# Attention phase in half-batches: plain fp32 products, 32-row outputs, restacking without DRAM

## The chip, the cores and the metric

The program runs on one core of a Trainium2 chip. The metric is device microseconds of one execution, the median of the runs. The kernel before took 2718.42, 2730.94 and 2730.32 us, median 2730.32.

## What is computed

For 16 batches of 512 tokens with 512 channels, x is normalised per token and attends to a context of the same size, and the result is added to x with a gate. Then x is normalised again and goes through eight experts, of which each token takes two, at most 1280 tokens for each expert.

```python
# attention; q is projected to 16 heads of 32, summed in groups of 4 -> 4 heads; k and v have 4 heads
q_g = einsum('bsi,ihd->bshd', layernorm(x), Wq).reshape(b, s, 4, 4, 32).sum(axis=3)
k, v = einsum('bsi,ihd->bshd', ctx, Wk), einsum('bsi,ihd->bshd', ctx, Wv)
attn = softmax(where(mask, q_g @ k.T, -inf) / 32 ** 0.5)
x = x + tanh(g_xattn) * ((attn @ v).reshape(b, s, 128) @ Wo)
# experts; C = 1280 places for each of 8 experts
logits = layernorm(x) @ gate_w + gate_b                  # 512 -> 8
topk_p, topk_i = top_k(softmax(logits), 2)               # shares renormalised over the two
rank = cumsum(chosen, axis=0)                            # tokens past rank C are dropped
h = relu(xin[e] @ w1[e] + b1[e]); out = (h @ w2[e] + b2[e]) * share
x = x + tanh(g_ffn) * scatter_add(out)
```

## The kernel before

The program has two phases, one after the other: `attention_phase`, which also does the routing (the gate product, the two best experts, ranks and the table of slots), and `expert_phase`. The change touches the first alone.

The attention phase goes through 16 batches. A batch is 16 units, each one head of one 128-token tile of queries (unit u is tile u // 4, head u % 4). Each engine runs an instruction stream that is written out slot by slot: `emit(b, ...)` writes 16 slots, one for each unit of batch b, and in a slot it writes what is due there for this batch, for the batch before (`prev`) and for the next one (`nxt`). `due(slot, ..., n, first, every)` says what falls in a slot; a number above 15 means a slot of the next batch's time. The order on an engine is therefore fixed by hand, and the engines meet at semaphores. Twelve of the batches run in a loop of two batches an iteration; the others are written out around it.

In slot s TensorE makes, in this order:

- the score product of unit s (L774), from `q_stack` and `k_stack`. These hold a high and a low part of q and k on different partition groups, so that one fp32r product of 128 rows gives the product of four part pairs
- one of the twelve steps that prepare the next batch (`prepare`, `A_STEPS`): four transposes of context chunks, the k product, four of normalised x, half of v, the q product, the other half of v
- the four transposes of the probabilities of unit s - 2 (L724 into `pT_ps`)
- per tile of queries: the transposed heads (`turn(oT_ps, o_sb)`), the transposes of the second normalised x, the gate product (L809, `xn2T` as weights and 8 columns)
- the product of the transposed probabilities with v for unit s - 3 (L831, `pT_sb` as weights, 32 columns, four in a row)
- per tile of queries the output projection with `Wo` (`product`, L63 to L65).

Operands of the large products are split in a high and a low fp32r part, and `product` issues three fp32r matmuls for one product (low by high, high by low, high by high):

```python
nc.tensor.matmul(out, w_lo, x_hi, start=start, stop=False)       # L63
nc.tensor.matmul(out, w_hi, x_lo, start=False, stop=False)       # L64
return nc.tensor.matmul(out, w_hi, x_hi, start=False, stop=stop) # L65
```

For the split, ScalarE copies the PSUM bank to the high part (L509) and VectorE subtracts it for the low part (L621). The banks of `a_ps` go round in the order of `RING`; `ring_free` waits until the user before has been read. L831, L809, L724 and the products L819 and L820 take plain fp32 operands; the profile has two records for each plain fp32 matmul (x8 for four), and one for a transpose or an fp32r matmul.

VectorE masks and finds the row minimum (L605), ScalarE takes the exponential (L491). ScalarE copies the transposed probabilities of even units (L525), VectorE those of odd ones (L655). k and q go from SBUF to DRAM (`park`) and from there to the stacks (`stack`, L366), two and four DMAs each, issued on SyncE's queue, which also carries all loads and stores of x. GpSimd normalises (L418, L437), adds up the ranks (L448), and issues the eight indirect DMAs of a batch that write the slot table (L474), all in one slot. L466 runs once a batch on GpSimd and serves as its mark.

Of the kernel before, what the change touches and what calls it, by code (L numbers as in the profile page):

```python
# [17 lines left out]
ALU = mybir.AluOpType  # L18
ACT = mybir.ActivationFunctionType
# [15 lines left out]
UNITS = NT * KVH  # L35
E, TOP_K, FF = 8, 2, 2048
# [31 lines left out]
def attention_phase(nc, a):  # L68
    with ExitStack() as ctx:
# [6 lines left out]
        def sem(name):  # L76
# [5 lines left out]
        ones = sb("ones", [P, P])  # L82
        zeros = sb("zeros", [P, D])
# [9 lines left out]
        w_split = {n: (sb(f"w{n}_hi", [P, ND, P], F32R), sb(f"w{n}_lo", [P, ND, P], F32R)) for n in "qk"}  # L93
        wv_parts = sb("wv_parts", [P, ND, 2, P], F32R)
        wq_sum = sb("wq_sum", [P, ND, P])
        wo_hi, wo_lo = sb("wo_hi", [P, D], F32R), sb("wo_lo", [P, D], F32R)
        gate_w = sb("gate_w", [P, ND, E])
# [8 lines left out]
        xT = (sb("xT_hi", [P, ND, S], F32R), sb("xT_lo", [P, ND, S], F32R))  # L106
        cT = (sb("cT_hi", [P, ND, S], F32R), sb("cT_lo", [P, ND, S], F32R))
# [12 lines left out]
        pT_sb = sb("pT_sb", [P, 2, S])  # L120
        inv_sum = sb("inv_sum", [P, KVH])
        o_sb = sb("o_sb", [P, P])
        oT_hi, oT_lo = sb("oT_hi", [P, P], F32R), sb("oT_lo", [P, P], F32R)
        x_again = sb("x_again", [P, 2, D])
        x2 = sb("x2", [P, 2, D])
        stats2 = sb("stats2", [P, 6])
        mean_var2 = sb("mean_var2", [P, 2])
        rstd2 = sb("rstd2", [P, 1])
        shift2 = sb("shift2", [P, 1])
        xn2 = sb("xn2", [P, 2, D])  # L130
        xn2T = sb("xn2T", [P, ND, P])
# [25 lines left out]
        o_bank = ps("o_bank", [P, S])  # L157

        o_ps, oT_ps, logit_ps = o_bank[:, 0:P], y_ps[:, 0:P], y_ps[:, 0:E]
# [13 lines left out]
        k_out = sem("k_out")  # L173
        q_out = sem("q_out")
# [4 lines left out]
        xn2_out = [sem(f"xn2_out{i}") for i in range(2)]  # L179
# [12 lines left out]
        pT_even = sem("pT_even")  # L192
        pT_odd = sem("pT_odd")
        weighed = sem("weighed")
        inv_set = sem("inv_set")
        o_set = sem("o_set")
        oT_made = sem("oT_made")
        oT_hi_set = sem("oT_hi_set")
        oT_lo_set = sem("oT_lo_set")
# [7 lines left out]
        xn2T_set = sem("xn2T_set")  # L207
        logits_made = sem("logits_made")
# [13 lines left out]
        J_K, J_V, J_Q, J_X = (max(j for j, (what, _) in enumerate(A_STEPS) if what == w) for w in "kvqx")  # L222
        LOADS = 6
        S_X = 5
        NCONST = 13
        PREPARE_AT = {2: "k", J_K: "q", J_X + 1: "v", NA: "rest"}
# [5 lines left out]
        RING = [("A", 0), ("A", 1), ("A", 2), ("X", 1), ("A", 3), ("A", 4), ("A", 5), ("A", 6), ("X", 2),  # L232
                ("A", 7), ("A", 8), ("A", 9), ("A", 10), ("X", 3), ("A", 11), ("X", 0), ("R", 0)]
        assert sum(what == "A" for what, _ in RING) == NA

        def ring_bank(user, par):

            return a_ps[:, (RING.index(user) + par * len(RING)) % 2]

        def ring_free(eng, user, b, through=0):  # L240


            r = RING.index(user)
            while True:
                r -= 2
                what, k = RING[r % len(RING)]
                of = b + r // len(RING)
                if isinstance(of, int) and of < -1:
                    return
                seq = {"A": of + 1, "X": of if k == 0 else of - 1, "R": of - 1}[what]  # L250
                if not isinstance(seq, int) or 0 <= seq < BATCHES:
                    break
# [983 lines left out]
```

## Time and profile before

| | us |
|---|---|
| runs, median | 2730.32 (2718.42 to 2730.94) |
| profiled execution, first to last instruction | 2700.8 |
| mark of the first batch to mark of the 16th | 142.1 to 845.5 |
| TensorE busy, whole span | 2597.4 (96%) |
| VectorE, ScalarE, GpSimd busy | 1074.0, 1056.1, 592.1 |

The profile gives only the span of the profiled execution, from its first to its last instruction; the runs' times also hold what lies around the span. The median is 29.5 us above the span, the fastest run 17.6 us. "PE" is TensorE's matmul queue, "PEld" its weight loads, "PEclk" the granted clock as a share of full speed. A matmul's own duration is longer than the distance to the next start, because matmuls overlap in the array: costs are read as start-to-start distances.

### The profile page before, as it was taken

To read this page: it belongs to the slowest core of one execution; us is meant where nothing else is said; L and a number is where in the kernel's file an instruction comes from. 1 tells how busy PE (TensorE), PEld (TensorE's weight loads), DVE (VectorE), ACT (ScalarE), POOL (GpSimd) and SP (SyncE) were. 2 spreads that over 40 slices of the span, in tenths; PEclk is the share of its full clock that TensorE was granted. 3 is DMA by queue.
4 is the path that set the end of the run, shared out by engine and by line. 5 is a ranking of instruction groups with operands and counts; after the bars stand their busy time and mean duration, and the time that the engine had idled before them with its cause. 6 is when DMAs were issued, how large, how long until landed. Compare 5 with 4: busy or idle time off the path is not lost.

```text
span 2700.8 us, 44779 instructions
## 1 busy us (share of the span) xinstructions
PE 2597.4 (96%) x14593; PEld 2315.3 (86%) x14593; DVE 1074.0 (40%) x2478; ACT 1056.1 (39%) x2035; POOL 592.1 (22%) x964
## 2 busy tenths in 40 slices
PE   5999999999993999999999999999999999999998
PEld 4999998999993889889889988988988898898897
DVE  4776776777762423312411421331241232123111
ACT  2554455455541433423423432342342343234222
POOL 2253444454534111111001111101100110110000
PEclk7998999999996999999999999999999999999999
DMA  9666565566542422411411421240142132123011
GB/s 215 211 175 168 167 179 156 170 175 176 168 122 64 137 47 75 102 23 33 123 39 32 110 65 27 70 107 17 30 127 44 32 102 72 28 67 94 6 16 20
DMA packets 208740, 255.77 MB, mean 95 GB/s; under 512 B 39664, under 2 KB 107024, under 8 KB 208528
## 3 DMA queue, kind: packets, MB, share of 16 engines
q1 hardware_dynamic: 186336, 211.06, 27.4%
q0 software_dynamic: 22192, 42.15, 8.7%
q8 instruction: 100, 1.64, 0.2%
q14 instruction: 112, 0.92, 0.1%
HBM read 176.41 MB, written 76.76 MB: 94 GB/s over the span
## 4 chain that ended last, share of the span: by engine, by line
PE 67%; DMA 0%; DVE 0%; ACT 0%; POOL 0%; SPq 0%; issue 0%; POOLq 0%; DVEq 0%; ACTq 0%
PE h_ps L63 11%; PE h_ps L65 11%; PE h_ps L64 11%; PE y_ps L65 11%; PE y_ps L64 11%; PE y_ps L63 11%; PE t_ps L1154 1%; DMA b_rows<-in_b 0%; POOL out_rows L1036 0%; POOLq L846 0%; ACT y_sb L1064 0%; DVE xT_lo L1097 0%; DVE w_lo L1103 0%; SPq L966 0%; SPq L968 0%
## 5 line engine op out<-in xcount | busy, mean ns | idle before, releaser
L1128 DVE TENSOR_TENSOR h_lo<-h,h_hi 128x384 fp32r<-128x384 f32 (+1 forms) x384 | 232.2, 605 | 1283.6 <-ACT h_hi L1081 1283.6
L1080 ACT ACTIVATE h<-h_ps,b1T 128x384 f32<-128x384 f32 (+1 forms) x384 | 237.0, 617 | 1169.6 <-PE h_ps L65 1169.6
L63 PE MATMUL h_ps<-xT_hi,w_lo 128*128 128x384 f32 (+1 forms) x1536 | 546.2, 356 | 2.6 <-DVE xT_lo L1097 1.5
L65 PE MATMUL h_ps<-xT_hi,w_hi 128*128 128x384 f32 (+1 forms) x1536 | 546.3, 356 | 0.0
L64 PE MATMUL h_ps<-xT_lo,w_hi 128*128 128x384 f32 (+1 forms) x1536 | 544.6, 355 | 0.0
L63 PE MATMUL y_ps<-w_hi,h_lo 128*128 128x512 f32 x1280 | 505.7, 395 | 0.0
L65 PE MATMUL y_ps<-w_hi,h_hi 128*128 128x512 f32 x1280 | 503.6, 393 | 0.0
L64 PE MATMUL y_ps<-w_lo,h_hi 128*128 128x512 f32 x1280 | 502.5, 393 | 0.0
L1036 POOL DMA_INDIRECT out_rows<-y_sb,give x80 | 132.8, 1660 | 882.3 <-ACT y_sb L1064 865.2
L63 PEld LDWEIGHTS h_ps<-xT_hi,w_lo 128*128 128x128 f32 x1536 | 289.4, 188 | 36.1 <-issue 5.1
L64 PEld LDWEIGHTS h_ps<-xT_lo,w_hi 128*128 128x128 f32 x1536 | 289.0, 188 | 30.8
L65 PEld LDWEIGHTS h_ps<-xT_hi,w_hi 128*128 128x128 f32 x1536 | 288.8, 188 | 20.3
L65 PEld LDWEIGHTS y_ps<-w_hi,h_hi 128*128 128x128 f32 x1280 | 240.2, 188 | 51.8
L64 PEld LDWEIGHTS y_ps<-w_lo,h_hi 128*128 128x128 f32 x1280 | 240.5, 188 | 42.9
L63 PEld LDWEIGHTS y_ps<-w_hi,h_lo 128*128 128x128 f32 x1280 | 240.7, 188 | 42.6
L831 PE MATMUL o_bank<-v,pT_sb 128*128 128x32 f32 x2048 | 261.1, 272 | 0.0
L831 PEld LDWEIGHTS o_bank<-v,pT_sb 128*128 128x128 f32 x2048 | 255.6, 196 | 0.4 <-DVE pT_sb L655 0.2
L1005 POOL DMA_INDIRECT x_rows<-xn_table,take x76 | 76.4, 1005 | 729.6 <-PE t_ps L1154 692.2
L1081 ACT ACTIVATE h_hi<-h_ps,b1T 128x384 fp32r<-128x384 f32 (+1 forms) x384 | 233.9, 609 | 0.0
L605 DVE CUSTOM_DVE_ANT_0 probs<-score_ps,mask_bias 128x512 f32<-128x512 f32 x256 | 176.0, 687 | 77.0 <-PE score_ps L774 56.3
L491 ACT ACTIVATE probs<-probs,row_min 128x512 f32<-128x512 f32 x256 | 184.7, 721 | 42.0 <-DVE row_min L605 40.0
L1103 DVE TENSOR_TENSOR w_lo<-staged,w_hi 128x1024 fp32r<-128x1024 f32 x128 | 156.8, 1226 | 70.3 <-ACT w_hi L1057 69.4
(142 smaller groups left out, 3040.7 us busy)
## 6 DMA issues: line engine op xcount, KB each, us to landing
staged<-in_w SPq DMA_DIRECT2D x256, 256.0 KB, 2.8
ctx_sb<-in_ctx SPq DMA_DIRECT2D x16, 1024.0 KB, 7.1
x_sb<-in_x SPq DMA_DIRECT2D x16, 1024.0 KB
k_stack<-k_parts SPq DMA_DIRECT2D x64, 256.0 KB, 5.0
q_stack<-q_parts SPq DMA_DIRECT2D x64, 256.0 KB, 4.6
x_again<-in_x SPq DMA_DIRECT2D x64, 256.0 KB, 4.0
out_rows<-x SPq DMA_DIRECT2D x64, 256.0 KB, 2.5
xn_table<-xn SPq DMA_DIRECT2D x64, 256.0 KB, 2.2
```

The lines of the kernel that those rows point to most:

```text
L63: nc.tensor.matmul(out, w_lo, x_hi, start=start, stop=False)
L64: nc.tensor.matmul(out, w_hi, x_lo, start=False, stop=False)
L65: return nc.tensor.matmul(out, w_hi, x_hi, start=False, stop=stop)
L491: nc.scalar.activation(probs[:, u % 4], probs[:, u % 4], ACT.Exp, bias=row_min[:, u % 4], scale=-1.0, accum_out=row_sum[:, u:u + 1]).then_ ...
L605: nc.vector.tensor_tensor_reduce(probs[:, s % 4], score_ps[:, s % 2], mask_bias[:, q], -SCALE, 1e30, ALU.add, ALU.min, row_min[:, s % 4]). ...
L831: last = nc.tensor.matmul(o_ps[:, h * HD:(h + 1) * HD], pT_sb[:, u % 2, t * P:(t + 1) * P], v_sb[pp][:, t, h * HD:(h + 1) * HD], start=(t ...
L1005: nc.gpsimd.indirect_dma_start(out=x_rows[:, t % 2], out_offset=None, in_=a["xn2_table"], in_offset=bass.IndirectOffsetOnAxis(ap=take[:, t ...
L1036: nc.gpsimd.indirect_dma_start(out=a["out"], out_offset=bass.IndirectOffsetOnAxis(ap=give[:, t0 + i, 0:1], axis=0), in_=y_sb[:, i], in_off ...
L1080: nc.scalar.activation(h[:, g % 2, 0:n], h_ps[:, g % 2, 0:n], ACT.Relu, bias=bias)
L1081: nc.scalar.activation(h_hi[:, g % 2, 0:n], h_ps[:, g % 2, 0:n], ACT.Relu, bias=bias)\
L1103: nc.vector.tensor_tensor(w_lo[:, f], staged[:, f % 2], w_hi[:, f].bitcast(F32), ALU.subtract)\
L1128: nc.vector.tensor_tensor(h_lo[:, g % 2, 0:n], h[:, g % 2, 0:n], h_hi[:, g % 2, 0:n].bitcast(F32), ALU.subtract).then_inc(h_lo_set, 1)
```

## The change

A batch is now worked in two halves of two query tiles. The unit order becomes half, head, tile of the half. The work that followed every tile of queries is moved later and, in part, done once a batch, and runs up to two batches behind (`prev2`); the loop covers ten batches. The parts:

1. k, q and v are plain fp32 products (4 matmuls of 512 columns each for k and q, 16 of 128 columns for v) from unsplit `xT`, `cT`. The splits of xT and cT go; k and q themselves are still split for the stacks. k and q are made over two slots each, v over four.
2. The transposed probabilities are kept for eight units, and v is the weight: 32 matmuls a batch with 32 output partitions and 256 columns, four neighbouring ones writing the four groups of 32 partitions of `o_bank`. The result is already transposed.
3. The inverse row sums are widened on GpSimd, transposed on TensorE (two transposes a half), and multiplied in (`oT`). The output projection is one plain fp32 matmul of 512 columns for each tile.
4. The gate product is made once a batch: four plain fp32 matmuls of 512 columns, each chunk to its own group of 32 partitions of `y_ps`, a copy (`l4`), and four products with `pick`, which add the groups.
5. k and q go from SBUF to the stacks directly, in 16 DMAs each of 32 partitions by 2 KB, in place of six.
6. ScalarE copies 11 of 16 transposed probabilities, VectorE 5. The eight indirect DMAs are spread over four slots.

```diff
-        w_split = {n: (sb(f"w{n}_hi", [P, ND, P], F32R), sb(f"w{n}_lo", [P, ND, P], F32R)) for n in "qk"}
-        xT = (sb("xT_hi", [P, ND, S], F32R), sb("xT_lo", [P, ND, S], F32R))
-        cT = (sb("cT_hi", [P, ND, S], F32R), sb("cT_lo", [P, ND, S], F32R))
+        xT = sb("xT", [P, ND, S])
+        cT = sb("cT", [P, ND, S])
-        pT_sb = sb("pT_sb", [P, 2, S])
+        pT_sb = sb("pT_sb", [P, HALVES, KVH, NT, HQ * P])
...
         A_STEPS = [("c", 0), ("c", 1), ("c", 2), ("c", 3), ("k", 0),
-                   ("x", 0), ("x", 1), ("x", 2), ("x", 3), ("v", 0), ("q", 0), ("v", 1)]
+                   ("x", 0), ("x", 1), ("x", 2), ("x", 3), ("q", 0), ("v", 0)]
+        A_AT = [[0], [1], [2], [3], [4, 5], [6], [7], [7], [8], [9, 10], [12, 13, 14, 15]]
+        A_OUT = [1, 2, 3, 4, 6, 7, 8, 8, 9, 11, 16]
+        T_INV = [9, 17]
+        T_TURN = [10, 18]
+        T_WEIGH = [11, 18]
+        T_INVT = [11, 19]
+        T_MULT = [12, 20]
+        T_Y = [13, 15, 21, 23]
+        T_LN2 = [18, 26]
+        T_XT = [28, 29, 30, 31]
+        T_XT_OUT = [t + 1 for t in T_XT]
+        T_L4, T_L4_OUT, T_LOGIT = 33, 34, 35
+        T_GATE, T_CHOSEN, T_EITHER, T_RATIO, T_INFO, T_RANK, T_SLOT = 36, 37, 38, 39, 40, 41, 42
+        T_ROUTE = [43, 44, 45, 46]
+        RING = [("A", 0, 0), ("A", 1, 1), ("A", 2, 0), ("A", 3, 1), ("C", 0, 0), ("A", 4, 1), ("A", 5, 0), ("A", 6, 1),
+                ("A", 7, 0), ("A", 8, 1), ("A", 9, 0), ("R", 0, 1), ("A", 10, 0),
+                ("X", 0, 1), ("X", 1, 1), ("X", 2, 1), ("X", 3, 1)]
...
+            def stack(n, to, of, parts, j, stacked):
+                since(sp, a_lo, n * len(LOWS) + LOWS.index(j) + 1, passed)
+                for g, part in enumerate(parts):
+                    for h in range(KVH):
+                        sp.dma_start(to[g * HD:(g + 1) * HD, h].bitcast(F32),
+                                     of[part][h * HD:(h + 1) * HD].bitcast(F32)).then_inc(stacked, 16)
...
+                elif what == "v":
+                    for c in range(ND):
+                        last = nc.tensor.matmul(bank[:, part * P:(part + 1) * P], cT[:, c, part * P:(part + 1) * P],
+                                                wv_raw[:, c], start=(c == 0), stop=(c == ND - 1))
                 else:
-                        for c in range(ND):
-                            last = product(nc, bank, w_hi[:, c], w_lo[:, c], x_hi[:, c], x_lo[:, c],
-                                           c == 0, c == ND - 1)
+                    of, w, j_of = (xT, wq_sum, J_X) if what == "q" else (cT, wk_raw, J_C)
+                    for c in range(part * ND // 2, (part + 1) * ND // 2):
+                        pe.wait_ge(a_hi, n * NA + j_of + c + 1)
+                        last = nc.tensor.matmul(bank, w[:, c], of[:, c], start=(c == 0), stop=(c == ND - 1))
...
+                        nc.tensor.matmul(y_ps[:], oT[:, w], wo[:], start=True, stop=True).then_inc(y_made, 1)
...
+                        for c in range(ND):
+                            last = nc.tensor.matmul(y_ps[c * HD:(c + 1) * HD, :], gate_w[:, c], xn2T[:, c],
+                                                    start=True, stop=True)
...
+                        for t in range(NT):
+                            last = nc.tensor.matmul(ring_bank("C", 0)[:, t * E:(t + 1) * E], l4[:, t * P:(t + 1) * P], pick[:],
+                                                    start=True, stop=True)
...
-                        for t in range(NT):
-                            last = nc.tensor.matmul(o_ps[:, h * HD:(h + 1) * HD], pT_sb[:, u % 2, t * P:(t + 1) * P],
-                                                    v_sb[pp][:, t, h * HD:(h + 1) * HD],
-                                                    start=(t == 0), stop=(t == NT - 1))
+                        for t in range(NT):
+                            for h in range(KVH):
+                                last = nc.tensor.matmul(o_bank[h * HD:(h + 1) * HD, half], v_sb[pp][:, t, h * HD:(h + 1) * HD],
+                                                        pT_sb[:, half, h, t], start=(t == 0), stop=(t == NT - 1))
...
-                        product(nc, y_ps[:], oT_hi[:], oT_lo[:], wo_hi[:], wo_lo[:], True, True).then_inc(y_made, 1)
```

## Rows read from the trace of the kernel before

**Rows 1.** Busy time of each engine, granted clock and DMA share in stretches of time.
```profile
0.00:59.00 59.00, 26.66 (x105) 21.24 (x106) 25.35 (x49) 10.65 (x20) 15.47 (x34) 0.78 0.96 193
189.00:245.90 56.90, 55.38 (x368) 52.02 (x367) 36.62 (x113) 25.84 (x63) 23.33 (x50) 0.85 0.55 150
292.80:342.10 49.30, 47.18 (x367) 44.09 (x366) 35.86 (x113) 25.52 (x63) 23.34 (x50) 1.00 0.62 172
389.00:447.00 58.00, 52.12 (x367) 48.81 (x366) 36.55 (x113) 25.71 (x63) 23.35 (x50) 0.91 0.53 146
638.70:685.60 46.90, 46.87 (x366) 44.02 (x365) 36.04 (x113) 25.91 (x62) 23.23 (x49) 1.00 0.62 179
817.40:845.50 28.10, 15.19 (x93) 13.29 (x93) 9.14 (x44) 3.49 (x9) 16.47 (x37) 0.68 0.16 56
880.00:2701.00 1821.00, 1806.80 (x8752) 1579.86 (x8752) 482.71 (x668) 637.80 (x1051) 208.29 (x155) 1.00 0.25 61
```

**Rows 2.** Groups by line and shape in the batch 638.7 to 685.6.
```profile
L831 PE MATMUL o_bank<-v,pT_sb 128*128 128x32 f32 x130 | 16.3, 269 | 0.0
L491 ACT ACTIVATE probs<-probs,row_min 128x512 f32<-128x512 f32 x16 | 11.5, 721 | 2.1 <-DVE row_min L605 2.0
L605 DVE CUSTOM_DVE_ANT_0 probs<-score_ps,mask_bias 128x512 f32<-128x512 f32 x16 | 11.0, 688 | 3.3 <-PE score_ps L774 2.5 <-PE pT_ps L724 0.3 <-issue 0.2
L655 DVE COPY pT_sb<-pT_ps 128x512 f32<-128x512 f32 x9 | 6.1, 677 | 0.0
L809 PE MATMUL y_ps<-gate_w,xn2T 128*128 128x8 f32 x32 | 3.8, 246 | 0.0
L749 PE MATMUL a_ps<-wv_parts,cT_lo 128*128 128x128 f32 x16 | 3.1, 236 | 0.0
L509 ACT ACTIVATE xT_hi<-a_ps 128x512 fp32r<-128x512 f32 x4 | 2.4, 597 | 2.4 <-PE a_ps L724 2.4
L65 PE MATMUL a_ps<-cT_hi,wk_hi 128*128 128x512 f32 x4 | 1.6, 394 | 0.0
```

**Rows 3.** TensorE's instructions in order: start us, us, line, result<-operands, count.
```profile
641.41 0.48 PE L774 MATMUL score_ps<-k_stack,q_stack 128*128 128x512 f32 x1
641.73 0.60 PE L724 MATMUL a_ps<-ident,ctx_sb 128*128 128x128 f32 x4
642.16 0.60 PE L724 MATMUL pT_ps<-ident,probs 128*128 128x128 f32 x4
642.60 0.98 PE L831 MATMUL o_bank<-v,pT_sb 128*128 128x32 f32 x8
643.41 0.48 PE L63 MATMUL y_ps<-wo_hi,oT_lo 128*128 128x512 f32 x1
...
643.97 0.39 PE L65 MATMUL y_ps<-wo_hi,oT_hi 128*128 128x512 f32 x1
644.19 0.39 PE L774 MATMUL score_ps<-k_stack,q_stack 128*128 128x512 f32 x1
...
660.22 0.96 PE L809 MATMUL y_ps<-gate_w,xn2T 128*128 128x8 f32 x8
661.03 1.06 PE L831 MATMUL o_bank<-v,pT_sb 128*128 128x32 f32 x8
...
664.35 0.28 PE L748 MATMUL a_ps<-wv_parts,cT_hi 128*128 128x256 f32 x1
...
666.20 0.60 PE L724 MATMUL pT_ps<-ident,probs 128*128 128x128 f32 x4
```

**Rows 4.** GpSimd before the stall at 210, and TensorE after it.
```profile
202.10 0.97 POOL L474 DMA_INDIRECT slot_table<-info,slot_i  x1 [0.30 <-issue]
208.59 0.24 POOL L403 TENSOR_SCALAR rstd<-mean_var 128x1 f32<-128x1 f32 x1 [5.52 <-issue]
211.70 0.54 PE L724 MATMUL a_ps<-ident,xn 128*128 128x128 f32 x3 [1.28 <-POOL xn L437]
```

**Rows 5.** The DMAs into q_stack: issue ns min/median/max, and the landing.
```profile
L366 SPq DMA_DIRECT2D q_stack<-q_parts x64: 318/432/929, 47.8 to 770.7; - x64
DMA to landing us min/median/max: 3.0/4.7/7.5
```

More of the change, by code:

```diff
@@ L236, in ring_bank, with unit @@
[L236 to L243, printed above, removed]
+        def unit(u):
+            half, rest = divmod(u, HU)
+            h, i = divmod(rest, HQ)
+            return half * HQ + i, h, half, i
+        T_INV = [9, 17]
[5 more added lines that the diff above has]
+        T_LN2 = [18, 26]
@@ L244, in ring_free, with ring_at, ring_bank @@
+        def ring_at(what, k):
+            return next(r for r, user in enumerate(RING) if user[:2] == (what, k))
+        def ring_bank(what, k):
+            return a_ps[:, RING[ring_at(what, k)][2]]
+        def ring_free(eng, what, k, b):
+            r = ring_at(what, k)
+            bank = RING[r][2]
             while True:
-                r -= 2
-                what, k = RING[r % len(RING)]
+                r -= 1
+                what, k, at = RING[r % len(RING)]
+                if at != bank:
+                    continue
@@ new lines, in leaves, with turned_by, await_turned @@
+        def leaves(slot, b, par, main, nxt):
+            return [(j, b + 1 - at // UNITS, par if at // UNITS else 1 - par) for j, at in enumerate(A_OUT)
+                    if at % UNITS == slot and (main if at // UNITS else nxt)]
+        def turned_by(u):
+            part = u + 1
+            n_dve = sum(t < part for t in DVE_TURNS)
+            return part - n_dve, n_dve
+        def await_turned(eng, b, u):
+            n_act, n_dve = turned_by(u)
+            since(eng, pT_act, b * (UNITS - len(DVE_TURNS)) + n_act)
+            since(eng, pT_dve, b * len(DVE_TURNS) + n_dve)
@@ new lines, in emit @@
+                    if (it := due(s, b, par, lives, [u + 2 for u in range(UNITS)])) and it[0] not in DVE_TURNS:
+                        u, bb, _ = it
+                        _, h, half, i = unit(u)
+                        act.wait_ge(turned, bb * UNITS + u + 1)
+                        since(act, weighed, (bb - 1) * HALVES + half + 1)
+                        nc.scalar.activation(pT_sb[:, half, h, :, i * P:(i + 1) * P],
+                                             pT_ps[:, u % 2].rearrange("p (t r) -> p t r", t=NT), ACT.Copy)\
+                            .then_inc(pT_act, 1)
@@ new lines, in emit @@
+                    if it := due(s, b, par, lives, T_TURN):
+                        half, bb, _ = it
+                        k = bb * HALVES + half
+                        pe.wait_ge(inv_set, k + 1)
+                        since(pe, x2_set, bb * NT + half * HQ)
+                        if half == 1:
+                            since(pe, l4_set, bb)
+                        for i in range(HQ):
+                            last = turn(invT_ps[:, i * P:(i + 1) * P], inv_wide[:, i])
+                        last.then_inc(inv_turned, 1)
```

602 lines of the change are left out of this document (295 added, 307 removed).

## The prediction

> **What bounds the kernel now.** I read the busy time by stretches first. Behind 880 us the expert phase runs with TensorE all but always busy, and the change does not touch it: 1821 us stay. In the attention phase the batch from 638.7 to 685.6 has TensorE busy for 46.87 of 46.90 us at full clock, VectorE for 36.0, ScalarE for 25.9 [rows 1]. So an undisturbed batch is TensorE's own instruction list. Half of the loop's batches take some 2 us more (292.8 to 342.1), and two take 57 and 58 us, with a granted clock of 0.85 and 0.91 [rows 1]. At the first of these GpSimd stands for 5.5 us behind its routing DMAs, x normalised for the second time comes late and TensorE waits for it 1.3 us [rows 4]; part of the batch then runs at the lower of its two clock levels (1.2 against 2.4 GHz), as its mean of 0.85 says. The reader is to see that only three things count: TensorE's list of a batch, waits that the new order puts into it, and the stretched batches.
>
> **TensorE's list, removed.** Durations overlap, so I take distances between starts [rows 3]. The weighing L831: a unit's eight records take 0.81 us (642.60 to 643.41), after a gate product 0.90 (four units of 16), together 13.3. The split products: the output projection with its first matmul takes 0.78 (643.41 to 644.19), four times 3.1; k and q are 24 matmuls at the 0.22 to 0.24 us of L65, 5.6. Half of v takes 1.85 (664.35 to 666.20), both 3.7. The gate product 0.81 (660.22 to 661.03), four times 3.2. Four turned heads at 0.11 (four transposes take 0.43): 0.4. Sum 29.3 us.
>
> **TensorE's list, added.** No row shows a plain fp32 matmul of many columns. Such a matmul has two records. Between 8 and 32 columns a record grows from 246 to 269 ns, 0.96 ns a column; an fp32r record grows from 236 (128 columns) to 394 (512), 0.41 ns a column, which is one column a cycle at 2.4 GHz [rows 2]. So a plain record passes its columns about twice. Bounds for 512 columns: 0.23 us a record (the fp32r distance) and 0.49 (0.96 a column). I take two passes, 0.43, as the slope is nearest to it; 0.215 for 256 columns, 0.11 for 128.
> - k and q: 16 records, 6.9. Output projection: 8 records, 3.4. v: 32 records, 3.5. So these cost 1.4 more than the 12.4 they replace: plain fp32 costs TensorE a little and relieves the other engines.
> - the `pick` products 8 records at 0.10 (as L809): 0.8; four transposes of the sums 0.4.
> - the weighing: 64 records of 256 columns. One after the other that is 13.8 and no gain. But each matmul writes only 32 partitions, and neighbours write different ones. No row shows such matmuls. The bounds: no overlap, 13.8; all four groups at once, 16 record times, 3.4. I take the middle one: a matmul's two records use the same group and must follow each other, the second of one can run beside the first of the next, so 16 matmuls take 17 record times, 3.7 a half, 7.3 a batch. This is the choice on which the forecast rests.
> - the gate product in four groups, by the same three cases: 3.4, 0.9, and 5 record times, 2.15.
>
> Sum 24.5 with half overlap: TensorE's list shrinks by 4.8 us, to 42.1. With none it is 32.2, 2.9 longer; with all 19.3, 10.0 shorter. Scores and the 112 other transposes stay.
>
> The row also shows what changing kinds costs: a product behind plain fp32 records takes 0.32 to the next start (641.41 to 641.73), one behind fp32r 0.23 (644.19 to 644.42 by its four transposes) [rows 3]; the 16 scores pay it before and after. The Trainium skill speaks against this change here: "TensorEngine Tiling (Array Packing)", section "Tiling Modes", says that a change of the tiling mode drains TensorE. Three groups a batch in the mode of 32 columns would be six changes; priced by the 0.09 us of the row above, as an estimate, 0.5 us a batch and 9 us in all, which I leave out of the sum. No row shows such a change.
>
> **The other engines.** ScalarE after: 16 exponentials with their read (0.72 + 0.19), 27 copies at 0.60, two small ones: about 32 us. VectorE: 16 masks (0.69 + 0.08), 5 copies at 0.68, 12 passes of that size for statistics and sums, two low parts, gating: about 32, less than its 36 [rows 1, 2]. Both stay below 42, so the freed splits are worth nothing by themselves; they cover the copies that moved to ScalarE. But TensorE's slots are now uneven: slots 2 and 11 hold the weighing (some 5 us), slots 0, 6 and 8 hold 1.2 us, while ScalarE and VectorE need 2.1 to 2.5 in each. The order lets TensorE lead by about one slot. Where it meets a bank of `a_ps` that ScalarE empties behind an exponential of the same slot (score 0.5, mask 0.77, exponential 0.91, copy 0.6, from the start of the slot before), it waits: I count 1 us at the fourth x chunk (slot 8), 0.8 at the third xn2 transposes (slot 14), 0.4 at k (slot 4). Sum 2.2 us, between 0 (the lead covers it) and 5 (TensorE takes ScalarE's and VectorE's pace in every light slot). A batch: 46.9 - 4.8 + 2.2 = 44.3, a gain of 2.6, times 16: 42 us.
>
> **SyncE.** q's stack is now 16 DMAs, 0.43 us each to issue [rows 5], 6.9 us, and the last must land before the next batch's first score. q_lo is ready some 2 us into slot 11; 6.9 and 3.0 to 4.7 of landing make 12 to 13.6 us. TensorE's slots 11 to 15 are 14.5 us. It is hidden with 1 to 2 us to spare. x_again and the stores behind them are due slots later. The park's round trip through DRAM goes, which was hidden.
>
> **Stretched batches, start, end.** The eight routing DMAs, about 1.3 us each from start to start, now come two a slot, and the second normalised x is read two slots after it is due, so the wait of [rows 4] should go with its clock loss. The idle before it is GpSimd's own ("issue") and nothing removes that, and the 2 us of each second batch have no part in the edits. I take half of the two times 10 us: -10. At the start the first score hangs on the stack as before, q is made earlier and costs more: -2 (between -6 and +4). At the end the half-batch's whole chain (weighing, two projections one after the other, four transposes through two banks, gate product, copy, `pick`) comes behind the last unit, where before three of four tiles were through, in a stretch with TensorE busy for 15 of 28 us and a low clock [rows 1]: +6 (0 to +12).
>
> **Sum.** -42 - 10 + 4 = -48. Against the profiled span, 2700.8: 2653. The median of the runs lies 29.5 above that span; with the same distance 2682. The stretches that vary from run to run (the runs differ by 12.5 us) are part of that distance.
>
> **Rivals.**
> A, full overlap: all four groups run at once in both records. For it: nothing in the array's rows forbids it, if both records of a matmul need not be kept apart. Against: they add to the same partitions. TensorE's list is then 36.9, and ScalarE and VectorE with 32 each are near; with 3.6 of waits a batch takes 40.5, 6.4 less, 102 in all: 2730 - 102 - 10 + 4 = 2622. Here the Trainium skill bears: "TensorE: Matmul & The Clock Gate", Part 3, gives 2.38 times for three column tiles of 32 columns with 512 streamed. By that the 17.2 us of weighing and gate product would be an estimated 7.2, against 9.5 in my sum, a time between the forecast and this rival. No row here shows it.
> B, no overlap, slower: each 32-column matmul holds the array as a full one does, as every row before does. TensorE's list grows by 2.9, with 0.6 of waits 3.5 (TensorE is then so long that the lead covers most), 56 in all, and +4 at the ends; with the stretched batches as they are, 2730 + 60 = 2790. It decides from 7.3 + 4.8 us for the weighing on: there the list is as long as before.
> C, late q: DMAs of 64 KB in a row of 16 land later than now, or SyncE is held up before them, and TensorE waits 2 us at each batch's first score; the stretched batches stay. The gain is 0.6 a batch: 2730 - 10 + 4 = 2724. For it: in [rows 5] an issue takes up to 0.93 us. Against: six DMAs and a round trip with two landings were hidden until now.
>
> **Chances.** Forecast 0.45, A 0.2, B 0.2, C 0.12, others 0.03. A difference over 0.5%, 14 us, is what a measurement tells from none. The forecast lies beyond that nearly always, A too: faster 0.66. C gives most of the same, 0.12. B and a part of the others: slower 0.22. The range leaves out B: 2615, a little below A, to 2760, where a list without shortening but with waits and little overlap ends. The forecast alone would be 2650 to 2710.
>
> **What would show it.** The o_bank group: 64 records a batch, four matmuls in 0.9 us from start to start right for the forecast, 1.7 for B, 0.45 for A. The k product's plain records 0.43 apart; at 0.23 the list is 9 us shorter than I say, and that would make the prediction wrong by itself. A mark-to-mark distance of L466's successor near 44.3. ScalarE near 32 us a batch. No wait of TensorE on q_stack behind the first batch; waits of about 1 us before the fourth x chunk. No batch near 57 us. If TensorE is busy for much less than 42 of the period, the uneven slots cost more than I counted.

## The result, and the profile of the changed kernel

The changed kernel takes 2624.91 us (median of 4 runs, 2623.73 to 2631.82), the kernel before on the same chip 2728.14 us (4 runs, 2718.42 to 2730.94): ratio 0.9636, 95% interval [0.9615, 0.9658]. That is 103 us less, where 48 was forecast; the time lies 10 us above the low end of the stated range (2615 to 2760). The profiled span is 2622.0 us.

Busy time by stretches (length, then TensorE, its weight loads, VectorE, ScalarE, GpSimd; granted clock, DMA share, GB/s), to be read beside [rows 1]: first the start, then three batches, the one behind the last that prepares a successor, the end and the expert phase.

```profile
0.00:59.00 59.00, 27.57 (x100) 19.66 (x101) 14.58 (x31) 11.44 (x21) 16.25 (x38) 0.80 0.89 167
161.60:209.20 47.60, 39.42 (x273) 28.21 (x272) 27.18 (x89) 27.82 (x63) 22.03 (x43) 0.93 0.55 157
516.10:559.40 43.30, 39.40 (x273) 27.30 (x272) 27.32 (x89) 28.08 (x63) 21.98 (x44) 0.96 0.61 171
559.40:600.00 40.60, 37.58 (x272) 26.58 (x271) 26.78 (x89) 27.35 (x63) 21.98 (x44) 1.00 0.67 179
723.40:749.30 25.90, 19.76 (x150) 11.84 (x151) 17.02 (x65) 12.15 (x30) 17.21 (x35) 0.92 0.34 112
749.30:766.10 16.80, 8.98 (x36) 5.53 (x35) 2.71 (x24) 3.19 (x6) 13.49 (x27) 0.50 0.10 32
801.00:2622.00 1821.00, 1806.91 (x8752) 1579.29 (x8752) 481.92 (x667) 637.91 (x1050) 206.38 (x155) 1.00 0.26 61
```

The expert phase is the same 1821 us. At full clock TensorE's list of a batch is 37.6 us (third batch row), against 46.9 before. But TensorE is no longer always busy: a usual batch takes 43.3 us. What TensorE waits for in that batch (us in total, times, longest):

```profile
PE score_ps L825 <- DMA q_stack<-q_lo: 2.4, 1, 2.4
PE a_ps L777 <- ACT xT L585: 1.1, 1, 1.1
PE a_ps L777 <- ACT xn2T L598: 0.4, 1, 0.4
```

So 43.3 is 37.6 of list, 3.9 of waits, and 1.8 by which the low clock stretches the same instructions (busy 39.4 against 37.6, clock 0.96 against 1.00). In this batch the clock stands at its lower level for 3.4 us, from 537.1 on, behind the wait for q; from 180 to 720 us there are nine such stretches and one of 6.8.

The 14 middle batches, from the second batch's first score to the 16th's, show the whole. TensorE waits 13.1 us in them before and 65.9 after, and its clock stands at the lower level for 27.3 and 42.8 us. With half of that time counted as lost, since the lower level is half of the upper, a middle batch is made up as follows (us). The list is what is left over; it comes out 0.2 short of the 37.6 above, as TensorE waits in part of the low time.

| | list | waits | low clock | sum |
|---|---|---|---|---|
| before | 46.9 | 0.9 | 1.0 | 48.8 |
| after | 37.4 | 4.7 | 1.5 | 43.7 |

TensorE's instructions in the batch from 516.1 to 559.4, beside [rows 3]: L825 is the score, L777 a transpose, L900 the weighing, L802 k and q, L796 v, L844 the output projection, L851 the gate product.

```profile
520.35 0.60 PE L777 MATMUL pT_ps<-ident,probs 128*128 128x128 f32 x4
520.88 1.93 PE L900 MATMUL o_bank<-pT_sb,v 128*32 128x256 f32 x32
522.74 0.50 PE L825 MATMUL score_ps<-k_stack,q_stack 128*128 128x512 f32 x1
523.08 0.60 PE L777 MATMUL pT_ps<-ident,probs 128*128 128x128 f32 x4
523.52 1.06 PE L796 MATMUL a_ps<-wv_raw,cT 128*128 128x128 f32 x8
...
525.52 1.02 PE L844 MATMUL y_ps<-wo,oT 128*128 128x512 f32 x2
526.38 1.05 PE L796 MATMUL a_ps<-wv_raw,cT 128*128 128x128 f32 x8
...
535.69 0.50 PE L825 MATMUL score_ps<-k_stack,q_stack 128*128 128x512 f32 x1 [2.39 <-DMA q_stack<-q_lo]
```

A half's weighing, 32 records of 256 columns, takes 1.86 us from start to start. In the trace the records come in groups of four, within 20 ns of each other, and the groups are 0.216 us apart (the first two 0.24): eight steps. An output projection takes 0.86 us for two records of 512 columns, 0.43 each.

The groups of the same batch by shape, beside [rows 2] (busy us, mean ns, idle before):

```profile
L562 ACT ACTIVATE probs<-probs,row_min 128x512 f32<-128x512 f32 x16 | 11.6, 722 | 7.2 <-DVE row_min L659 7.2
L659 DVE CUSTOM_DVE_ANT_0 probs<-score_ps,mask_bias 128x512 f32<-128x512 f32 x16 | 11.1, 692 | 14.8 <-PE score_ps L825 14.4 <-issue 0.4
L777 PE MATMUL a_ps<-ident,xn 128*128 128x128 f32 x32 | 4.7, 275 | 1.5 <-ACT xT L585 1.1 <-ACT xn2T L598 0.4
L900 PE MATMUL o_bank<-pT_sb,v 128*32 128x256 f32 x64 | 3.9, 382 | 0.0
L851 PE MATMUL y_ps<-xn2T,gate_w 128*32 128x512 f32 x8 | 1.9, 1062 | 0.0
```

VectorE now stands 14.4 us a batch waiting for scores: it has room. SyncE's q transfers in the same batch, and the issue times of all of them, beside [rows 5] (ns min/median/max):

```profile
523.94 4.99 SPq L380 DMA_DIRECT2D q_stack<-q_hi  x8
528.97 5.02 SPq L380 DMA_DIRECT2D q_stack<-q_lo  x8
534.17 0.95 SPq L416 DMA_DIRECT2D xn_table<-xn  x2
...
L380 SPq DMA_DIRECT2D q_stack<-q_hi x128: 512/591/1573, 42.4 to 698.8; - x128
L380 SPq DMA_DIRECT2D q_stack<-q_lo x128: 507/591/3067, 47.5 to 704.2; - x128
```

Sixteen of them occupy SyncE for 10.1 us, 0.63 from start to start. The last is through at 534.0, the score waits until 535.69. Where [rows 4] had GpSimd standing for 5.5 us behind its routing DMAs, this batch's follow each other without a stand:

```profile
535.49 0.97 POOL L545 DMA_INDIRECT slot_table<-info,slot_i  x1 [0.30 <-issue]
536.77 0.97 POOL L545 DMA_INDIRECT slot_table<-info,slot_i  x1 [0.30 <-issue]
```

**Where the time went, in the two profiled executions.** The first score starts at 54.7 before and 54.1 after. From there to the first score of the next batch it is 41.3 and 40.9. The next 14 batches, score to score, take 683.8 and 611.4 us: 48.84 and 43.67 each. The last batch's 15 further units take 36.0 and 27.6; from the last score to the first expert product it is 64.8 and 66.9. The sum is -79.8, the spans differ by 78.8. The other 24 us of the medians' difference come from the kernel before: its profiled execution was a quick one of a kernel that varies.

### The profile page after: what moved, and what is told of

The parts are those of the page before. It is cut to its first block, busy times and chain, and to the rows that moved or that the text cites. A ratio compares the mean times of both kernels' runs of the same rounds, so it can differ in the third digit from the quotient of the medians.

```text
span 2622.0 us, 40626 instructions
## 1 busy us (share of the span) xinstructions
PE 2456.2 (94%) x13121; PEld 2033.3 (78%) x13121; DVE 928.0 (35%) x2086; ACT 1087.8 (41%) x2051; POOL 570.4 (22%) x872
## 4 chain that ended last, share of the span: by engine, by line
PE 69%; DMA 0%; DVE 0%; ACT 0%; POOL 0%; issue 0%; SPq 0%; POOLq 0%; DVEq 0%; ACTq 0%
PE h_ps L67 11%; PE h_ps L69 11%; PE h_ps L68 11%; PE y_ps L69 11%; PE y_ps L68 11%; PE y_ps L67 11%; PE t_ps L1216 1%; DMA b_rows<-in_b 0%; POOL out_rows L1098 0%; POOLq L908 0%; ACT y_sb L1126 0%; DVE xT_lo L1159 0%; SPq L1028 0%; DVE w_lo L1165 0%; SPq L1030 0%
## 5 line engine op out<-in xcount | busy, mean ns | idle before, releaser
L67 PEld LDWEIGHTS y_ps<-w_hi,h_lo 128*128 128x128 f32 x1280 | 240.6, 188 | 42.8 <-DVE y_sb L1177 0.2
L825 PE MATMUL score_ps<-k_stack,q_stack 128*128 128x512 f32 x256 | 144.5, 564 | 58.1 <-DMA q_stack<-q_lo 41.0
L777 PE MATMUL pT_ps<-ident,probs 128*128 128x128 f32 x1024 | 161.7, 283 | 1.3 <-ACT probs L562 0.7
```

Of the source, the lines that this page charges most:

```text
L777: return nc.tensor.transpose(to, of, ident[:])
L825: nc.tensor.matmul(score_ps[:, s % 2], q_stack[par][:, h, q * P:(q + 1) * P], k_stack[par][:, h], start=True, stop=True).then_inc(scored, 1)
```

## The experiments

The expert phase takes 1819 to 1821 us in all of them, and the first score starts between 51.6 and 57.8 us. Each is given as its ratio to the kernel before on the same chip; that kernel's median was 2727.78 us (13 runs) beside runs 6, 10 and 11, and 2714.8 (13 runs twice) beside the others. "Batch" is the distance from first score to first score; batches are numbered from 0, and the loop of the kernel before starts an iteration at batches 1, 3, 5, 7, 9 and 11, that of the changed kernel at 2, 4, 6, 8 and 10.

**1. The kernel before again.** Unchanged.

> The kernel before, unchanged, profiled and timed again. Theory: a run's time is its span plus about 2 us (as in the kernel after: 2623.73 against a span of 2622.0), so the profiled execution of before, with a span of 2700.8, was a quick one, and most of the 27 us between it and the median are further stretched batches (57 us in place of 47 to 49). Expected: spans of 2716 to 2729, and a profile with three to five marks 55 us or more apart, where the first had two. Rival: the 27 us lie outside the span (loading, start); then the spans are near 2701 again at times near 2728.

2713.97 us (10 runs, 2699.79 to 2724.88), ratio 1.0002 [0.9972, 1.0033]; its ten spans are 2698.0 to 2723.1. Each time is its own span plus 1.75 us, as the theory has it. So of the 29.5 us only that much lies around the span: the rest, and the spread, lie inside it. Of its 14 middle batches one takes 59.4, one 53.4, six 48.3 to 50.4 and six about 47; three to five of 55 or more were expected. In the longest, GpSimd's and TensorE's timelines have

```profile
404.41 0.98 POOL L474 DMA_INDIRECT slot_table<-info,slot_i  x1 [7.63 <-issue]
...
417.22 0.73 PE L724 MATMUL a_ps<-ident,xn 128*128 128x128 f32 x4 [3.89 <-POOL xn L437]
```

Behind that wait the clock is at its lower level for 10.2 us. That is TensorE's wait of [rows 4], but GpSimd stands at another place: not behind the eight routing DMAs but ahead of one of them. The profiled execution of the kernel before has the same in its longest batch, 57.9 us:

```profile
401.63 0.98 POOL L474 DMA_INDIRECT slot_table<-info,slot_i  x1 [6.28 <-issue]
```

Both are the 43rd routing DMA of the program. All 13 traces of this case, of whatever version, have a stand of 3.0 to 8.4 us ahead of the 43rd and of no other; elsewhere GpSimd is idle for at most 1.7 us before one. Why it is that one, the traces do not show.

**2. k and q through DRAM.** Of the changed kernel only part 5 is undone.

```diff
...
+                for part in range(2):
+                    sp.dma_start(to[part], of[part][:].bitcast(F32)).then_inc(out, 16)
+
+            def stack(n, to, of, parts, out, stacked):
+                since(sp, out, (n + 1) * 32, passed)
                 for g, part in enumerate(parts):
-                    for h in range(KVH):
-                        sp.dma_start(to[g * HD:(g + 1) * HD, h].bitcast(F32),
-                                     of[part][h * HD:(h + 1) * HD].bitcast(F32)).then_inc(stacked, 16)
+                    sp.dma_start(to[g * HD:(g + 1) * HD].bitcast(F32),
+                                 of[part].rearrange("(h p) s -> p h s", p=HD)).then_inc(stacked, 16)
```

> The kernel after with k and q brought to the stacks through DRAM again (two stores, a wait, four loads, as before) in place of 16 direct DMAs each. In the kernel after, the 16 DMAs of q take 0.63 us each to issue, 10.1 us, and TensorE waits 34 us in ten batches for the last of them at the first score. Theory: the chain of issues sets the batch; the round trip is 2 x 0.43 + 2.4 + 4 x 0.43 + 4.7 = 9.7 us against 10.1 + 2.5 to 3, so some 3 us a batch go with the waits and the low clock after them: 2580 to 2595. Rival: the bytes and landing are what is late, and the round trip moves more of them: 2625 or more, with the wait still there.

2595.61 us, ratio 0.9550 [0.9502, 0.9598], 0.9 points below the changed kernel. No wait for `q_stack` is left. Its batches alternate; busy time in two that follow each other, and VectorE's and TensorE's timeline in a later long one:

```profile
241.00:281.30 40.30, 37.72 (x273) 26.73 (x272) 27.24 (x89) 27.75 (x63) 21.96 (x43) 1.00 0.73 210
281.30:328.60 47.30, 41.12 (x272) 28.22 (x271) 26.60 (x88) 27.07 (x61) 21.68 (x42) 0.89 0.59 174
...
481.50 0.69 DVE L670 CUSTOM_DVE_ANT_0 probs<-score_ps,mask_bias 128x512 f32<-128x512 f32 x1 [5.43 <-issue]
...
482.25 0.49 PE L836 MATMUL score_ps<-k_stack,q_stack 128*128 128x512 f32 x1 [2.40 <-DVE row_min L670]
```

In the first batch of each further iteration (4, 6, 8 and 10), where the loop has jumped back, VectorE stands 5.4 to 6.4 us with nothing to wait for that the profile shows; TensorE, which now leads by little, waits for it, and the clock falls. In the changed kernel the wait for q falls on the same place; that it covers this one is what runs 7 and 8 bear out.

**3. The weighing in the other order.** All four tiles of one head, then the next head: neighbours write the same 32 partitions.

```diff
-                        for t in range(NT):
-                            for h in range(KVH):
+                        for h in range(KVH):
+                            for t in range(NT):
```

> The kernel after with the two loops of the weighing exchanged, so that the four matmuls of one group of 32 partitions follow one another and neighbours in the stream write the same group. Nothing else changes. Theory: the 32 records of a half took 1.86 us because all four groups ran at once; now they take 16 pairs one after another, 32 x 0.215 = 6.9 us, 10 us a batch more on TensorE, less the 3 us that it waited for q anyway: 7 us a batch, 16 x 7 = 112: about 2735. Rival (each record is short because it loads only 32 columns of weights or streams at another rate, whatever its neighbours): no change, 2625.

2667.29 us, ratio 0.9812 [0.9763, 0.9860]. A half's weighing in TensorE's timeline:

```profile
503.44 4.59 PE L900 MATMUL o_bank<-pT_sb,v 128*32 128x256 f32 x32
507.96 0.50 PE L825 MATMUL score_ps<-k_stack,q_stack 128*128 128x512 f32 x1
```

4.52 us in place of 1.86, so 9.0 a batch at full clock against 3.7. The order of the two loops alone costs TensorE 5.3 us a batch; the batches grow by 3.0 (654.0 us for the middle 14 against 611.4), as no wait for `q_stack` is left from 200 to 700 us, and the program by 1.8%. The theory's 6.9 a half was too much, and the rival, that a record is short whatever its neighbours, is out. The records do not name their head; by their distances eight follow each other 0.216 us apart, and a second such row starts 7 ns behind the fifth record of the first, while three of the first are still to come.

**4. The output projection split again.** High and low part of the heads, three fp32r products; the split placed ahead of the slot's other copies in ScalarE's and VectorE's order.

```diff
...
+                        act.wait_ge(oT_set, bb * HALVES + half + 1)
+                        since(act, y_made, bb * NT + half * HQ)
+                        nc.scalar.activation(oT_hi[:], oT[:], ACT.Copy).then_inc(oT_hi_set, 1)
...
+                        nc.vector.tensor_tensor(oT_lo[:], oT[:], oT_hi[:].bitcast(F32), ALU.subtract).then_inc(oT_lo_set, 1)
...
-                        nc.tensor.matmul(y_ps[:], oT[:, w], wo[:], start=True, stop=True).then_inc(y_made, 1)
+                        product(nc, y_ps[:], oT_hi[:, w], oT_lo[:, w], wo_hi[:], wo_lo[:], True, True).then_inc(y_made, 1)
```

> The kernel after with the output projection as three fp32r products of the split heads and the split Wo, the heads split by ScalarE (0.38 us) and VectorE (0.42 us) once a half. Theory: TensorE gains 4 x (0.86 - 0.70) = 0.6 us a batch, which the wait for q swallows, and the first projection of a half comes some 1.3 us later behind two slots' other work: same, 2620 to 2635. Rival (the plain product is what made the kernel fast, since the split sat on the way of the projection): slower by 1.5 us a half, 48 us, about 2670.

2659.95 us, ratio 0.9790 [0.9741, 0.9839]: 1.5 points worse than the changed kernel. TensorE's waits from 200 to 700 us:

```profile
PE a_ps L817 <- ACT cT L594: 19.0, 10, 2.0
```

The k product waits in each batch for a copy that stands in ScalarE's queue behind the split, which waits for VectorE. Two theories are left: the products themselves, or the place of the split.

**5. The same split, placed behind the slot's copies.** The added lines of 4, moved down in both queues.

> As e3_splity, but the split of the heads stands behind the copies of the slot on ScalarE and behind the low parts on VectorE, so that the copy of the fourth context chunk, on which the k product waited 1.9 us a batch there, does not stand behind it. Theory: of the 35 us that e3_splity was slower than the kernel after, 30 were that place in the queue: 2627 to 2640. Rival (the longer chain from the weighing to the projection costs by itself): 2650 to 2660.

2622.98 us, ratio 0.9655 [0.9610, 0.9701]; the wait is down to 1.6 us in three places. So the place was the whole difference, and the plain fp32 projection in place of the split one is neutral in this kernel. The plain products for k, q and v were not tried against split ones.

**6. That part alone in the kernel before.** One plain projection of unsplit heads, the low part of `Wo` and of the heads gone.

```diff
-                        product(nc, y_ps[:], oT_hi[:], oT_lo[:], wo_hi[:], wo_lo[:], True, True).then_inc(y_made, 1)
+                        nc.tensor.matmul(y_ps[:], oT[:], wo[:], start=True, stop=True).then_inc(y_made, 1)
```

> The kernel before with one part of the change alone: the output projection is one plain fp32 matmul of 512 columns of the unsplit heads and Wo. Off the path: a batch's four projections cost TensorE 4 x 0.86 in place of 4 x 0.78 us (3.1), +0.3 us a batch, 5 us in all, and VectorE loses four passes of 128 columns (0.3 us each), which are worth nothing behind a TensorE that is always busy. Theory (neutral): ratio 0.999 to 1.003, 2712 to 2722 beside 2714 of the kernel before. Rival (the wait for the low part of the heads is on the path): 2 to 3 us a batch less, 2670 to 2680.

2717.57 us (10 runs), ratio 0.9958 [0.9937, 0.9979]: 0.4% faster, some 11 us, between the theory's "same" and the rival's 40. In the profile before, TensorE waits for the low part of the heads five times between 180 and 720 us, and those waits have no counterpart here. The list, and the first of the four long ones:

```profile
PE y_ps L63 <- DVE oT_lo L625: 7.7, 5, 2.0
...
299.62 0.47 PE L63 MATMUL y_ps<-wo_hi,oT_lo 128*128 128x512 f32 x1 [1.88 <-DVE oT_lo L625]
```

The four of 1.8 to 2.0 us stand in batches 5, 7, 9 and 11, each the first of an iteration: they are the 2 us by which batches 5, 9 and 11 (49.3, 49.1 and 48.7) exceed their neighbours. The gain itself is not to be seen in this run's profile. There an undisturbed batch takes 47.4 us (the plain projection costs TensorE 0.5 more than the split one in this kernel), the waits for the second normalised x are 9.6 us in place of 5.4, and the middle 14 batches take 699.6 us, more than before. One profile of a kernel that varies this much does not show where 11 us went.

**7. The loop written out, changed kernel.** The loop over two batches becomes ten copies of its body.

```diff
-            with eng.Fori(0, 5) as i:
+            for i in range(5):
```

> The kernel after with its loop written out: the ten batches of the five iterations stand one after another, nothing else changes. In the kernel after, all batches of the loop take 43 to 44.5 us from mark to mark, and the first one written out behind it 40.6; in its variant with k and q through DRAM again (2595.6 us) they alternate between 40.3 and 47 to 49.5, with VectorE idle for 5.4 us behind the branch. Theory: the branch back costs an iteration 5 us or so, and in the kernel after half of it falls in the wait for q_stack: 2 to 3 us for each of five branches goes, 10 to 15 us: about 2612. Rival (the q wait alone sets the period, branch or none): 2625, all batches at 43 to 44.

2610.59 us, ratio 0.9609 [0.9559, 0.9658], which overlaps the changed kernel's interval: no difference shown. TensorE still waits at scores, some 3 us a batch; the releaser isn't named, the place is that of the wait for q. Between 200 and 700 us:

```profile
PE score_ps L825 <- issue: 35.4, 12, 4.0
```

**8. Both: DRAM round trip and written-out loop.** The edits of 2 and 7.

> k and q through DRAM again and the loop written out. Theory: with the q wait gone (40.3 us a batch where no branch is in it) the branches are all that is left, 7 to 9 us for each of five: 2595.6 - 5 x 8 = about 2556, all marks 38.5 to 40.5 apart. Rival (the long batches are those that hold some other wait, of the DMA queues or of GpSimd's routing): marks still alternate, 2590 or more.

2559.04 us (2554.99 to 2565.11), ratio 0.9425 [0.9380, 0.9471]: the fastest version, 156 us below the kernel before. Twelve of the 14 middle batches take 38.2 to 38.8 us. One of them, and GpSimd in the exception of 48.3:

```profile
390.70:429.30 38.60, 37.64 (x273) 26.75 (x272) 27.07 (x89) 27.26 (x64) 21.97 (x43) 1.00 0.73 220
...
363.72 0.98 POOL L556 DMA_INDIRECT slot_table<-info,slot_i  x1 [8.43 <-issue]
```

With the loop written out the direct restacking costs 0.9609 - 0.9425 = 1.8 points, 50 us or 3.3 a batch; with the loop only 0.9, since the jump's wait takes its place. GpSimd's stand is ahead of the 43rd routing DMA once more. Here it reaches TensorE by another way than before, the widened row sums that part 3 gave to GpSimd:

```profile
371.56 0.69 PE L788 MATMUL y_ps<-ident,inv_wide 128*128 128x128 f32 x2 [7.47 <-POOL inv_wide L515]
```

**9. The loop written out, kernel before.** The edit of 7.

> The kernel before with its loop of six iterations written out. Its marks are 46.95 us apart in one batch of an iteration and 49 to 59 in the other. Theory: both the 2 us and the stretches of 10 come from the branch (an engine idle for 2 to 6 us behind it, then the lower clock): all marks 46 to 47, 6 x 2 + 2 to 5 x 10 us less: 2665 to 2685, with less spread from run to run. Rival, mine of the prediction (the eight routing DMAs in a row hold GpSimd up): the stretches stay, 2700 to 2710.

2699.99 us (10 runs), ratio 0.9925 [0.9895, 0.9955], weaker than expected. Between 200 and 700 us the list of TensorE's waits is empty. So the waits of the kernel before, for the low part of the heads and for the second normalised x, are not there without the loop; in both of its traces the middle batches have those over 0.3 us in the first batch of an iteration alone. The middle 14 batches take 673.5 us (before 683.8, and 688.3 in run 1). Yet single ones take 46.8 to 55.1. The longest, and the first of its stretches at the low clock:

```profile
334.80:389.90 55.10, 55.10 (x366) 51.45 (x366) 35.91 (x113) 25.65 (x61) 23.38 (x50) 0.84 0.54 155
...
334.90:345.10 10.20, 10.20 (x45) 9.46 (x45) 4.87 (x14) 3.36 (x8) 7.92 (x11) 0.51 0.39 132
```

Here the clock fell to its lower level while TensorE was busy all the time, and ahead of the fall too. Every batch of 48 us or more in this trace holds one or two such stretches, 3.4 to 10.2 us long, and exceeds the others (46.8) by half of their length. What started them the profile does not show.

**10. Half the routing DMAs, kernel before.** The entries of each token's second choice are left out of the slot table.

```diff
-                        for k in range(TOP_K):
+                        for k in range(1):
```

> The kernel before with only four of a batch's eight routing DMAs (the entries of each token's second choice are left out of the slot table, so the experts work on fewer tokens' data, in the same number of instructions). If GpSimd's stand behind the eight DMAs makes the stretched batches, as the prediction had it, they go with the halving: 16 batches at 47 to 49 us, 10 to 20 us less, 2694 to 2704. Rival (the clock falls with no help from GpSimd, as it did in the kernel before with its loop written out): no measurable difference, 2708 to 2720, with the odd pair of 52 to 59 us still there.

2686.83 us (4 runs, 2677.64 to 2706.86), ratio 0.9881 [0.9831, 0.9930]. No middle batch is above 50.1, and TensorE's only wait from 200 to 700 us is

```profile
PE y_ps L63 <- DVE oT_lo L625: 0.8, 3, 0.4
```

The 14 middle batches take 674.0 us. Another 16 us go at the end: last score to first expert product is 48.8 in place of 64.8. GpSimd's idle times of 3.2 to 5.5 us behind its routing DMAs now end with VectorE's mean and variance, so it is early and not late; its stand ahead of the 43rd routing DMA (5.6 us) has moved from batch 7 to batch 12, where TensorE does not feel it. So with four DMAs the batches of 53 to 59 us did not occur, worth 10 to 14 us as in the theory; those of 48 to 50 remain, now by stretches of 3.4 and 6.8 us at the low clock as in run 9. But run 9 gains the same in the middle (673.5) with all eight DMAs, so one profile of each does not settle how many long batches GpSimd makes. The gain at the end had been expected by neither.

**11. All eight routing DMAs in one slot, changed kernel.**

```diff
-        T_ROUTE = [43, 44, 45, 46]
+        T_ROUTE = [43]
```

> The changed kernel with the eight routing DMAs of a batch in one slot again, in place of four slots with two each. GpSimd is then held for some 10 us in a row (8 x 1.3). If the spreading of part 6 is what took the stretched batches away, some batches are 5 to 10 us longer: 2640 to 2680. Rival (the later reading of the second normalised x, two slots behind its due time, or more, covers it): the same within 0.3%, 2617 to 2633, marks still 43 to 44.5 us apart.

2626.43 us, ratio 0.9634 [0.9614, 0.9654], no difference. In both versions the eight follow each other every 1.3 us (GpSimd's rows above): with four slots of 2.7 us and 2.6 us of DMAs in each, the spreading changes nothing. GpSimd is idle for over 3 us next to a routing DMA five and six times between 180 and 720 us, but all but one of these end with VectorE's `inv`, so there GpSimd is not what is late. The one left in each is ahead of the 43rd routing DMA, 3.6 us. In neither does TensorE wait for the second normalised x, which is read later. So the spreading of part 6 did nothing. That the later reading took the stands off TensorE's path is what is left; it was not tried alone.

## Why the forecast was wrong, by its steps

The sign and the bound were right; the size was short by 57 us (2682 against 2624.9). Of these 31 lie in the sum (2653 forecast for the span, 2622 measured) and 27 in the distance added to it.

**The step that failed most: overlap of the weighing.** The prediction let a matmul's two records follow each other with only the second beside the next one's first: 17 record times, 3.7 us a half. Measured are eight steps of 0.216 for 32 records, 1.86 a half, 3.7 a batch in place of 7.3: rival A's size. The records do not name their group, but eight steps of four leave one reading: the second record of a matmul goes in the next step together with those of the other three groups. The gate product likewise: 1.0 us at full clock against 2.15. Together they take 4.7 us a batch more off the list. Run 3 shows that the distinct partition groups of neighbours do it. The rule cited from the Trainium skill for rival A ("TensorE: Matmul & The Clock Gate", Part 3) gives 2.38 times for three column tiles; here four take 1.86 us where 32 steps of 0.216 would take 6.9, 3.7 times. The Trainium skill says in the same part that matmuls start strictly in program order; run 3, where by the distances a head's records start between those of the head before it, does not agree.

**The mode change** that I left out as 0.5 us a batch is about that: four transposes ahead of the weighing take 0.53 us to its start, elsewhere 0.44, and its last step adds 0.13 to eight of 0.216. With three such groups that is 0.7 us a batch, about half of it inside the times just given. What the Trainium skill says in "TensorEngine Tiling (Array Packing)", section "Tiling Modes", agrees with this, at a small price.

**Plain fp32** was right: 0.43 us a record of 512 columns, from a slope between 8 and 32 columns. The four projections cost 3.4 as said, v 3.7 against 3.5, and k and q with the scores behind them came out as summed. TensorE's list was forecast at 42.1 and is 37.6; the 4.5 are weighing and gate product, and the other differences nearly cancel.

**Waits.** 1.1 us at the fourth x chunk (1 forecast) came as forecast, 0.4 at the third transposes of the second x is half of the 0.8; the one at k came once, with 0.9. ScalarE has 28 us a batch and VectorE 27, not 32 each. The wait that I said would not be there, for q, is 2.4 us: that is rival C's mechanism. The step was the 6.9 us of issue, hidden with 1 to 2 us to spare, from the 0.43 of large DMAs out of DRAM; these issue at 0.63, 10.1 us for 16, and TensorE's shortened list left less cover. Run 2 removes the wait, and run 8 prices it at 3.3 us a batch, clock included. So A and C both happened: -4.5 a batch beyond the forecast in the list, +1.7 in waits in this batch and +2.5 in the mean of the middle 14 (4.7 for 2.2).

**What fitted by luck.** A batch was forecast at 44.3 and takes 43.7, but as a sum of errors: 4.7 us less of list, 2.5 more of waits, and 1.5 of low clock that the 44.3 does not have. Rival A's total, 2622, is 3 us from the measured time, yet it has 40.5 us a batch and starts from a median 28 us above what its terms can reach.

**Stretched batches.** I had half of 20 us going with the waits for GpSimd. Those waits did go (not by the spreading: run 11), but a stretch at the low clock in most batches, behind the wait for q, came in: a middle batch loses 1.5 us to it, where it lost 1.0 before. I had also said that the 2 us of each second batch have no part in the edits. In the kernel before they are TensorE's wait for the low part of the heads (run 6), which the plain projection does away with. And TensorE's waits for GpSimd come from two stands there: one behind the eight DMAs in the first batch of an iteration, gone with the loop written out (run 9) and not felt with four DMAs (run 10), and the one ahead of the 43rd routing DMA. What makes the clock fall with no wait at all stays open.

**Start and end.** First score 0.6 us earlier (-2), the end 2.1 us later (+6). But "a batch's gain times 16" was too simple: the first batch gains 0.4 and the last 8.4. Put together: 14 x (-9.5 list + 3.8 waits + 0.5 clock) = -72, with -8.4, -0.4, -0.6 and +2.1 the 80 that were measured.

**The distance to the median.** That the median "lies 29.5 above that span" and the changed kernel has the same distance was false. The time is the span plus 1.75 us (run 1, each of ten). The other 28 us lie inside the spans of the slower runs. The two profiled executions of the kernel before differ by 6.9 us: the irregular middle batches make 4.5 and the last batch 4.8, the rest takes off 2.4. The slower executions were not profiled. The changed kernel's runs lie within 8 us, 1.75 above their spans, so the offset had to be dropped.

## What to carry to other kernels

When a product has 32 output rows, let neighbouring matmuls write four different partition groups and put that loop innermost: at the same instruction count it ran 2.4 times faster than with the group changing last (1.86 us against 4.52). Count a queue's issue time from DMAs of the same kind, since a transfer cut in more pieces can cost more on its queue than a detour through DRAM; and after shortening the bounding engine's list, ask anew which waits its length was covering. Before a profiled span is carried to a median, look at how far the spans of several runs lie apart.

## What the runs showed of the hardware that was not expected

- Plain fp32 matmuls on four groups of 32 output partitions run together, both records of each, in steps of 0.216 us for 256 columns. With eight records in a row on one group the next group starts, by the distances, behind the fifth (run 3).
- A DMA of 32 partitions by 2 KB from SBUF to SBUF costs SyncE 0.63 us from start to start; one of 256 KB from DRAM 0.44 (1.77 us for four).
- Where a loop jumps back VectorE stood for 5.4 to 6.4 us (run 2); with the loop written out it did not (run 8).
- GpSimd stood for 3.0 to 8.4 us ahead of the 43rd indirect DMA into the slot table in all 13 traces, with eight or four of them a batch, and ahead of no other.
- The clock fell for 10.2 us to its lower level while TensorE's busy time had no gap (run 9).
- A split placed ahead of other copies in ScalarE's order cost 1.35 points of the whole program, behind them nothing (runs 4 and 5).
